# A mixing layer with a top-2 LoRA layer: queue of the mixing weights, place of the LoRA-A projection, and a PSUM target for one gate operation

### What is the reference?

```python
y     = einsum('bct,bcd->bdt', x, W[condition]).reshape(2048, 512)
base  = y @ base_W.T                              # 512 x 512
top_vals, top_idx = top_k(y @ gate_W.T, 2)        # 28 logits
gate  = zeros.at[rows, top_idx].add(softmax(top_vals))
h     = einsum('nd,erd->ner', y, lora_A) * (gate * 2)[:, :, None]
out   = x + base + einsum('ner,eor->no', h, lora_B)
```

### What does the change do?

The mixing weights move from the head of SyncE's queue to ScalarE's, behind the conditions; the load of x group 2 moves behind both halves of LoRA-A. `project` is cut in two: for group 0 the part on the high weights comes before the mix of group 2 and the part on the low weights after it. ScalarE and VectorE split the LoRA-A weights before they split y of group 1, and ScalarE casts base weight 0 before y of group 2. The idle matmuls go from 32 to 24. `second`, an operand of the gate, is written to 28 free columns of the PSUM bank of the projection instead of SBUF.

```diff
-WARM_UP = 32
+WARM_UP = 24
@@ SyncE's queue
-            sp.dma_start(mix_w[:], mix_weights).then_inc(mix_w_loaded, 16)
             load_x(0)
             load_x(1)
-            load_x(2)
             load_hl(0)
             load_hl(1)
+            load_x(2)
@@ ScalarE
             act.dma_start(cond[:], cond_row).then_inc(cond_loaded, 16)
+            act.dma_start(mix_w[:], mix_weights).then_inc(mix_w_loaded, 16)
...
             mixed_hi(0)
-            mixed_hi(1)
             hl_w_split(0)
             hl_w_split(1)
+            mixed_hi(1)
+            base_w_split(0)
             mixed_hi(2)
-            for k in range(TC - 1):
+            for k in range(1, TC - 1):
                 base_w_split(k)
@@ VectorE
-                nc.vector.tensor_scalar(second[:], expert[:], top_atf[:, 1:2], ratio[:], ALU.is_equal, ALU.mult
+                second = hl_ps[g % 2][:, HL_END:HL_END + E]     # HL_END = 512 - E
+                nc.vector.tensor_scalar(second, expert[:], top_atf[:, 1:2], ratio[:], ALU.is_equal, ALU.mult
                                         ).then_inc(second_ready, 1)
...
             mixed_lo(0)
-            mixed_lo(1)
             hl_w_split(0)
             hl_w_split(1)
+            mixed_lo(1)
@@ TensorE: project(g) = project_on_hi(g), then project_on_lo(g) (the hl_w_lo products)
             mix(0)
             mix(1)
+            project_on_hi(0)
             mix(2)
-            project(0)
+            project_on_lo(0)
             project(1)
```

More of the change, by code:

```diff
@@ L34, in mixed_lora_ffn @@
     HALF = D_OUT // 2
-    assert T % P == 0 and EK <= P and HL <= 512 and D_OUT <= 512 and TC == 4 and BATCHES == 4 and GROUPS > 4
+    assert T % P == 0 and EK <= P and HL + E <= 512 and D_OUT <= 512 and TC == 4 and BATCHES == 4 and GROUPS > 4
     x_g = x.rearrange("(g p) t -> g p t", p=P)
@@ L83, in mixed_lora_ffn @@
         norm = sb("norm", [P, 1])
-        second = sb("second", [P, E])
         gate = sb("gate", [P, E])
@@ L139, in mixed_lora_ffn @@
         LAST = GROUPS - 1
+        HL_END = 512 - E
         POOL_LO = 2
@@ L308, in gating @@
                 dve.wait_ge(second_ready, g + 1)
-                nc.vector.scalar_tensor_tensor(gate[:], expert[:], top_atf[:, 0:1], second[:],
+                nc.vector.scalar_tensor_tensor(gate[:], expert[:], top_atf[:, 0:1], second,
                                                ALU.is_equal, ALU.add).then_inc(gate_ready, 1)
@@ L407, in mix, with project_on_hi @@
                 last.then_inc(mixed, 1)
-            def project(g):
+            def project_on_hi(g):
                 hl, i = hl_ps[g % 2], g % Y_BUFS
@@ L422, in project, with project_on_lo @@
                         nc.tensor.matmul(hl[:, 0:HL], y_lo[i][:, k, :], hl_w_hi[:, k, :], start=False, stop=False)
+            def project_on_lo(g):
+                hl, i = hl_ps[g % 2], g % Y_BUFS
                 for k in range(TC):
@@ L428, in project @@
                 last.then_inc(hl_done, 1)
+            def project(g):
+                project_on_hi(g)
+                project_on_lo(g)
             def base_on_hi(g, bank, cols=slice(0, D_OUT)):
```

### What does the profiler show before the change?

The page is one execution under the profiler, slowest core; times in us unless marked ns, Lnnn a source line. Parts: engine busy times, 40 slices in busy tenths (PEclk is TensorE's granted clock), DMA queues, the critical chain, the costliest instruction groups (busy, mean ns, idle before and its releaser), DMA issues.

```text
span 115.3 us, 2085 instructions
## 1 busy us (share of the span) xinstructions
PE 111.2 (96%) x690; PEld 98.9 (86%) x690; DVE 61.5 (53%) x202; ACT 27.0 (23%) x72; POOL 18.0 (16%) x72
## 2 busy tenths in 40 slices
PE   6989999999999999999999999999999999999990
PEld 6979888889898988989898888989898898988890
DVE  2167996726265382726547282644728264563651
ACT  4089143104021210402121030312113040211110
POOL 3706787002020200202020020200000000000000
DMA  2999999302020110202010020202002020200214
GB/s 67 313 340 351 299 386 385 139 0 94 0 97 0 40 51 0 91 0 97 3 63 28 0 91 0 96 4 86 5 0 91 0 95 2 91 0 0 91 38 144
DMA packets 6171, 10.60 MB, mean 92 GB/s; under 512 B 658, under 2 KB 1426, under 8 KB 6162
## 3 DMA queue, kind: packets, MB, share of 16 engines
q1 hardware_dynamic: 6160, 10.48, 26.2%
q10 hardware_dynamic: 2, 0.00, 0.0%
HBM read 6.28 MB, written 4.19 MB: 91 GB/s over the span
## 4 chain that ended last, share of the span: by engine, by line
PE 96%; ACT 1%; DVE 0%; issue 0%
PE out_ps L435 13%; PE out_ps L437 13%; PE out_ps L448 13%; PE yT_ps L405 12%; PE hl_ps L418 7%; PE out_ps L469 7%; PE hl_ps L422 6%; PE out_ps L471 6%; PE hl_ps L426 6%; PE out_ps L473 6%; PE gT_ps L479 3%; PE gT_ps L459 3%; ACT y_hi L226 1%; ACT hl_w_hi L248 1%; DVE result L337 0%
## 5 line engine op out<-in xcount | busy, mean ns | idle before, releaser
L435 PE MATMUL out_ps<-base_w_hi,y_hi 128*128 128x512 f32 (+1 forms) x68 | 25.6, 380 | 0.0
L437 PE MATMUL out_ps<-base_w_hi,y_lo 128*128 128x512 f32 (+1 forms) x68 | 25.5, 379 | 0.0
L330 DVE TENSOR_TENSOR result<-out_ps,x_all 128x512 f32<-128x512 f32 x15 | 10.4, 690 | 26.9 <-PE out_ps L473 26.8
L192 POOL COPY blocks<-mix_w 32x32 f32 x62 | 14.4, 233 | 51.0 <-PE yT_ps L405 46.5
L226 ACT CAST y_hi<-yT_ps 128x512 fp32r<-128x512 f32 x15 | 8.8, 588 | 55.0 <-PE yT_ps L405 55.0
L282 DVE TENSOR_TENSOR y_lo<-yT_ps,y_hi 128x512 fp32r<-128x512 f32 x15 | 10.4, 691 | 14.2 <-ACT y_hi L226 14.2
L448 PE MATMUL out_ps<-base_w_lo,y_hi 128*128 128x512 f32 (+1 forms) x68 | 17.4, 380 | 0.0
L405 PEld LDWEIGHTS yT_ps<-blocks,x_all 128*128 128x128 f32 x120 | 15.9, 195 | 1.1
L405 PE MATMUL yT_ps<-blocks,x_all 128*128 128x128 f32 x120 | 16.0, 278 | 0.0
L418 PE MATMUL hl_ps<-hl_w_hi,y_hi 128*128 128x252 f32 x64 | 14.1, 301 | 0.4 <-ACT hl_w_hi L248 0.4
L437 PEld LDWEIGHTS out_ps<-base_w_hi,y_lo 128*128 128x128 f32 x68 | 12.8, 188 | 2.0
(11 more groups left out here) (43 smaller groups left out, 102.7 us busy)
## 6 DMA issues: line engine op xcount, KB each, us to landing
x_all<-x SPq DMA_DIRECT2D x16, 256.0 KB, 8.2
out<-result SPq DMA_DIRECT2D x15, 256.0 KB, 2.0
base_w<-base_wT SPq DMA_DIRECT2D x4, 256.0 KB, 5.3
hl_w<-hl_wT SPq DMA_DIRECT2D x2, 252.0 KB, 4.8
lb<-lora_b SPq DMA_DIRECT2D x1, 448.0 KB, 7.8
out<-result SPq DMA_DIRECT2D x2, 128.0 KB, 1.7
mix_w<-mix_weights SPq DMA_DIRECT2D x1, 64.0 KB, 1.9
cond<-condition ACTq DMA_DIRECT2D x1, 0.2 KB
```

The costliest lines, as they stand in the source:

```text
L192: last = nc.gpsimd.tensor_copy(blocks[own, g % BLOCK_BUFS, own], mix_w[:, bass.ds(picks[b], 1), :].rearrange("p a d -> p (a d)"))
L435: nc.tensor.matmul(out_ps[bank][:, cols], y_hi[i][:, k, :], base_w_hi[:, k, cols], start=(k == 0), stop=False)
L437: nc.tensor.matmul(out_ps[bank][:, cols], y_lo[i][:, k, :], base_w_hi[:, k, cols], start=False, stop=False)
```

### How long did it take before?

| what | value |
|---|---|
| median time | 117.21 us |
| profiled execution, time / span | 117.05 us / 115.3 us |
| TensorE matmul busy | 111.2 us (96% of the span) |
| VectorE / ScalarE / GpSimd busy | 53% / 23% / 16% |
| chain that ended last | PE 96%, ACT 1% |
| TensorE idle in 4 to 8 us / 8 to 12 / 12 to 16 / 16 to 28 | 0.42 / 0.02 / 0.00 / 0.00 us |
| granted clock in each 4 us stretch from 0 to 28 us | 1.00 |
| DMA rate, 4 to 8 us | 326 GB/s |
| loads of x, issue to landing, shortest | 2.7 us |
| `second` (L304), first group / second group | 1.16 / 0.29 us |

### What was expected?

TensorE was taken to bound the kernel, so only the start could gain: first mix about 0.5 us earlier, less 0.3 to 0.5 us more idling, base products about 0.25 earlier; 117.2 - 0.25 = 116.95, predicted 116.9 us, range 116.4 to 117.5.

### Did it help?

The kernel now needs 1.1% more time.

The changed kernel takes 118.56 us (median of four runs, 118.24 to 118.92), against 117.47 us for the kernel before beside it (117.21 to 117.83): a ratio of 1.011, 95% interval 1.0079 to 1.0141. It is slower by 1.1%. The profiled execution took 118.45 us with a span of 116.7 us, 1.4 us more than before.

A forecast was written before the change was run, and what follows sets the result against it.

The forecast's parts named there:

- the term for the landing of the weights: Kernel start: mixing weights, issued about 0.5 us later on the other queue, land 1.9 us after issue, near 3.2.
- The way to the other side: During the mixes: fewer idle matmuls and new gaps halve the clock, costing 1.6 us, about 118.5 us; slower had chance 0.11.
- the short gap that the prediction had in mind: Before the first mix: idle matmuls end about 0.9 us sooner, at 3.7; first mix starts at 4.0 to 4.1.
- TensorE bounds the kernel: Whole kernel: TensorE is busy for 96% of the span, idle only some 0.4 us after the first mix.
- The sum for the reordered loads: Up to the base products: first mix about 0.5 us earlier, LoRA-A halves near 6.1 and 6.8, base products about 0.25 earlier.
- The gate operation in PSUM: Off TensorE's path: its first execution takes 1.16 us, but nothing on TensorE waits for the gate.

The follow-up runs named there:

- run 24: Not a run label: "had run 24 idle matmuls" is a verb and a count, said of the changed kernel (32 to 24 idle matmuls), 118.56 us.

### Why was the prediction wrong?

The prediction was 116.9 us (116.4 to 117.5); measured were 118.56, 1.1% over the kernel before.

**The main cause: the load of the mixing weights, moved to ScalarE's queue, took 3.3 us to land instead of 1.9.** With that one load put back at the head of SyncE's queue, all else as changed, the kernel took 116.94 us, 0.9978 of before. The weights have only 64 KB, but the first mix can't start without them, and on the other queue their packets went behind those of x on the same DMA engines: with the other loads held back the same load on the same queue took 1.8 us. The Trainium skill (DMA: Bandwidth & Descriptors, Issuing engines are not separate DMA queues) states that transfers issued from different engines run on the same 16 DMA engines and interleave; the trace agrees that the engines are shared: from 3 to 3.5 us SyncE's queue took 73.1% of them and ScalarE's 32.2%. Before that, from 2.5 to 3 us, SyncE's queue had 99.8% to itself, and the weights, issued from 1.28 to 1.62 us, had not moved a packet.

**The step that failed.** It is the term for the landing of the weights. The prediction took 1.9 us, the landing time of the weights as the first load with nothing ahead of them, and used it for a load that would have 256 KB of x0 issued ahead of it and x1 right beside it. It put the landing near 3.2 us and the first mix at 4.0 to 4.1; measured were 4.57 and 5.38. The profile before had a warning: loads of x (256 KB each) that shared the engines took 2.7 us at the shortest.

**What came on top: TensorE's rate.** The first mix was late by 0.79 us against the kernel before, but the base products by 1.41, because the first two mixes took 3.65 us instead of 2.11; of the 2.33 us together, 0.92 came back, since the projection no longer waited for LoRA-A. Their weight loads took 333 ns instead of 192. The idle matmuls come one per 106 ns for 128 columns in the kernel before (32 of them from 0.99 to 4.38 us), 1.2 columns a nanosecond, which fits the lower level of the clock (1.2 GHz); the base products, 0.23 us for 512 columns, come to 2.2 a nanosecond, which fits only the upper one (2.4 GHz). In the changed kernel TensorE had run 24 idle matmuls and then nothing for 1.65 us, and it came to its fast rate only near the end of the second mix. With 42 idle matmuls reaching up to the first mix, the mixes ran at 192 ns and the kernel took 117.59 us: in the profiled runs 1.1 us of the lost time at the start is the rate and 0.5 us the late start, by the ratios of all runs about 0.6 and 0.9 us. The Trainium skill (TensorE: Matmul & The Clock Gate, Wait — 56ns, not 53.3ns?) gives 106.7 ns from start to start for 128 columns while the array is cold and 55.6 once warm; the trace agrees on the first, with the 106 ns of the idle matmuls. The granted clock read 1.00 in every stretch of the profile all along, so for this the durations have to be read.

**The way to the other side was named, and its figure came out by luck.** The prediction said that fewer idle matmuls and new gaps could leave the mixes at half the clock, for 118.5 us, and gave slower a chance of 0.11. Measured were 118.56, but not by that sum: the rate cost 1.1 us in the profiled runs (by the ratios 0.6), not 1.6, and the rest was the late start, where the prediction had an earlier one. The chance was too small even for the short gap that the prediction had in mind (the end of the idle matmuls near 3.7, the first mix at 4.0 to 4.1): with 24 idle matmuls as the only edit and the first mix at 4.05 us, the profiled run had most of two mixes at 333 ns. That kernel took 1.0027 of before (0.9978 to 1.0077): its mixes took 1.21 us longer but started 0.54 us earlier. With the load put back in the changed kernel and the first mix at 4.10 us the mixes ran at 192 ns, so a short gap leaves either rate possible.

**What was right.** TensorE bounds the kernel behind the start: from the first base product to the end it is 104.0 us before and after. The sum for the reordered loads was right in size, though only in a kernel without the moved load: there the first mix began at 4.10 us (predicted 4.0 to 4.1), LoRA-A's first half landed at 6.08 us (predicted 6.1), and the base products began 0.26 us earlier (predicted 0.25). The first of these is partly luck: that mix waited last for x group 0, a load for which the prediction has no term. The gain, 0.2%, is within the measurement's uncertainty. In the changed kernel itself the halves of LoRA-A landed at about 5.5 and 7.0 us (predicted 6.1 and 6.8), and nothing waited for them. The gate operation in PSUM was off the path: it takes 301 to 310 ns instead of 291 to 299, without the single one of 1160 ns, and nobody waits for it in either trace.

**What stays open.** Which runs come to the fast rate early is not settled by the program alone, and no run here shows what decides it: with the moved load as the only edit, six runs took 117.50 to 117.87 us and two 119.19 and 119.41. Those six have no profile, so their mixes were not seen.

### What carries over to other kernels?

A landing time belongs to a load with what is queued ahead of it; a small load that the first matmul needs should be first on the engines, and here another queue did not make it so. Work that only keeps TensorE busy should last until its first real operand is there: cutting it and delaying the operand at once cost 0.6 to 1.1 us of rate besides the delay itself. And a wait near the start can hide a slower stretch ahead of it (the wait for LoRA-A hid about 1 us of the changed kernel's late mixes), so price each piece by when the first bound stage starts.

### What did the runs show of the hardware?

- A load of 256 bytes issued behind 64 KB on its own queue and beside two loads of 256 KB on the other took 2.62 us; its small size did not bring it in early.
- A load of 64 KB took 1.8 us from issue to landing with nothing beside it, and 3.3 us on the same queue beside two loads of 256 KB on another.
- Weight loads of 128 x 128 float32 took 333 ns at TensorE's slower rate and 192 at its faster, while the granted clock read 1.00 in every stretch of the profile.
- One program, with nothing changed between its runs, gave two clusters 1.6 us apart (117.5 to 117.9 and 119.2 to 119.4 us); the one profile, of the slower kind, has the first three mixes at 333 ns a weight load, but for a few.
